# Softmax sums on column tiles: full-width products first and last, four banks in place of two

## What was changed

The four full-width products of a batch stand at the two ends: those of the denominators come first and open their banks (start), the tiles accumulate on them; the values' tiles open their banks and the full-width products of the values come last. Denominators lie in banks 4 and 5 (one for each g), values in banks 6 and 7, where each pair of sums shared a bank before. The readers take two half banks in one instruction. The second norm's transposes go to bank 3 in place of bank 6, and the cross `queries` wait for `exact_quotient` in place of `cross_attention`.

```diff
-                vec.tensor_tensor(o2[:], ps[:, 5, :], rden[:], ALU.mult).then_inc(v_rd, 1)
+                vec.tensor_tensor(o2[:].rearrange("p (g n) -> p g n", g=2), ps[:, 4:6, 0:N], rden[:].rearrange("p (g n) -> p g n", g=2),
+                                  ALU.mult).then_inc(v_rd, 1)
...
-                vec.scalar_tensor_tensor(out=o2[:], in0=ps[:, 4, :], scalar=-1.0, in1=rden[:], op0=ALU.mult, op1=ALU.mult).then_inc(v_o2, 1)
+                vec.scalar_tensor_tensor(out=o2[:].rearrange("p (g n) -> p g n", g=2), in0=ps[:, 6:8, 0:N], scalar=-1.0,
+                                         in1=rden[:].rearrange("p (g n) -> p g n", g=2), op0=ALU.mult, op1=ALU.mult).then_inc(v_o2, 1)
...
-                    low(6, xn2T, NUP, v_xl[1])
+                    low(3, xn2T, NUP, v_xl[1])
...
-                sc.activation(rden[:], ps[:, 5, :], ACT.Ln).then_inc(a_ln, 1)
+                sc.activation(rden[:].rearrange("p (g n) -> p g n", g=2), ps[:, 4:6, 0:N], ACT.Ln).then_inc(a_ln, 1)
...
-                    copy_xn(1, b + 1, 6, xn2T[0], NUP)
+                    copy_xn(1, b + 1, 3, xn2T[0], NUP)
...
                 pe.wait_ge(g_one, b + 1)
+                pe.wait_ge(a_e, exps_until(b, 0))
                 for g in range(2):
-                    o = slice(g * N, (g + 1) * N)
+                    te.matmul(ps[:, 4 + g, 0:N], O2[par][:], expT[:, 0, g, :], start=True, stop=False)
+                for g in range(2):
                     for j in range(NPAIR):
-                        if g == 0:
-                            pe.wait_ge(a_e, exps_until(b, max(2, 1 + j)))
-                        te.matmul(ps[32 * j:32 * j + 32, 5, o], O1[par][:].rearrange("p a i -> p (a i)"), expT[:, 1 + j, g, :],
-                                  start=True, stop=False)
-                    last = te.matmul(ps[:, 5, o], O2[par][:], expT[:, 0, g, :], start=False, stop=True)
+                        if g == 0 and j > 1:
+                            pe.wait_ge(a_e, exps_until(b, 1 + j))
+                        last = te.matmul(ps[32 * j:32 * j + 32, 4 + g, 0:N], O1[par][:].rearrange("p a i -> p (a i)"),
+                                         expT[:, 1 + j, g, :], start=False, stop=True)
                 last.then_inc(p_den, 1)
...
                 for g in range(2):
-                    o = slice(g * N, (g + 1) * N)
                     for j in range(NPAIR):
-                        te.matmul(ps[32 * j:32 * j + 32, 4, o], V1[par][:, g * NPAIR + j].rearrange("p a i -> p (a i)"),
+                        te.matmul(ps[32 * j:32 * j + 32, 6 + g, 0:N], V1[par][:, g * NPAIR + j].rearrange("p a i -> p (a i)"),
                                   expT[:, 1 + j, g, :], start=True, stop=False)
-                    last = te.matmul(ps[:, 4, o], V2[par][:, g * HG:(g + 1) * HG].rearrange("p h i -> p (h i)"), expT[:, 0, g, :],
+                for g in range(2):
+                    last = te.matmul(ps[:, 6 + g, 0:N], V2[par][:, g * HG:(g + 1) * HG].rearrange("p h i -> p (h i)"), expT[:, 0, g, :],
                                      start=False, stop=True)
                 last.then_inc(p_av, 1)
...
-                    transpose_tiles(6, xn2, p_xn[1])
+                    transpose_tiles(3, xn2, p_xn[1])
...
-                    ge(pe, v_o2, b + 1)
+                    ge(pe, v_rd, 2 * b + 2)
                     queries(4, 4, xn2T, v_xl[1], b + 2, p_q2)
```

## The program it belongs to

```python
q = (x @ Wq).reshape(B, N, HEADS, hd).transpose(0, 2, 1, 3)
k = (context @ Wk).reshape(B, M, HEADS, hd).transpose(0, 2, 1, 3)
v = (context @ Wv).reshape(B, M, HEADS, hd).transpose(0, 2, 1, 3)
scores = jnp.einsum('bhid,bhjd->bhij', q, k) * scale
attn = jax.nn.softmax(scores, axis=-1)
out = jnp.einsum('bhij,bhjd->bhid', attn, v)
return out.transpose(0, 2, 1, 3).reshape(B, N, DIM) @ Wo
```

## Baseline

| | before |
|---|---|
| median of 3 executions | 2492.46 us |
| the profiled execution | 2493.15 us |
| its span | 2491.4 us |
| PE, DVE, ACT, POOL busy | 2417.1, 2049.2, 1294.7, 814.9 us |
| from one batch to the next, attention phase | 21.72 us |

### Its profile

The page is one execution under the profiler, slowest core; times in us unless marked ns, Lnnn a source line. Parts: engine busy times, 40 slices in busy tenths (PEclk is TensorE's granted clock), DMA queues, the critical chain, the costliest instruction groups (busy, mean ns, idle before and its releaser), DMA issues. The chain is left out here.

```text
span 2491.4 us, 60018 instructions
## 1 busy us (share of the span) xinstructions
PE 2417.1 (97%) x20282; PEld 1537.7 (62%) x20282; DVE 2049.2 (82%) x3663; ACT 1294.7 (52%) x2063; POOL 814.9 (33%) x1339
## 2 busy tenths in 40 slices
PE   6999999999999999999999889999999899989999
PEld 4676666667766666777666544444444344448888
DVE  6888877888888788888878878888999999986665
ACT  4444444444444444444444457776888744443332
POOL 4444444444444444444444312222554500000000
PEclk9999999999999999999999989999999999999999
DMA  3111111111111111111111057776988799999996
GB/s 100 42 37 41 37 40 36 41 41 41 37 41 37 40 36 41 41 37 40 40 37 36 27 193 266 263 267 221 288 288 287 267 334 303 305 329 330 332 335 250
DMA packets 165020, 361.48 MB, mean 145 GB/s; under 512 B 17387, under 2 KB 57899, under 8 KB 164984
## 3 DMA queue, kind: packets, MB, share of 16 engines
q1 hardware_dynamic: 141128, 293.11, 35.7%
q10 hardware_dynamic: 23856, 67.91, 6.8%
HBM read 184.79 MB, written 176.16 MB: 145 GB/s over the span
## 5 line engine op out<-in xcount | busy, mean ns | idle before, releaser
L1784 PE MATMUL ps<-R,wh 128*128 (+1 forms) x2304 | 697.8, 381 | 7.6 <-DVE R L1477 4.2
L1784 PE MATMUL ps<-R,wl 128*128 (+1 forms) x1152 | 438.4, 381 | 0.0
L1784 PEld LDWEIGHTS ps<-R,wh 128*128 128x128 f16 x2304 | 226.1, 98 | 301.0 <-issue 20.9
L1859 PE MATMUL ps<-wh,R 128*128 128x256 f16 x1536 | 253.8, 274 | 3.7 <-DVE R L1639 3.7
L1859 PE MATMUL ps<-wl,R 128*128 128x256 f16 x768 | 210.4, 274 | 0.0
L796 ACT ACTIVATE expT<-ps 128x512 f32<-128x512 f32 x320 | 170.1, 607 | 63.7 <-PE ps L956 63.3
L595 DVE TENSOR_REDUCE mtile<-ps 128x16 bf16<-128x1280 f32 x128 | 191.0, 1492 | 11.5 <-PE ps L931 11.4
L358 POOL TENSOR_TENSOR ve<-mv,epst 128x2 f32<-128x2 f32 x192 | 38.4, 200 | 495.2 <-DVE mv L499 495.2
L1784 PEld LDWEIGHTS ps<-R,wl 128*128 128x128 f16 x1152 | 113.1, 98 | 129.6 <-issue 1.9
L1731 ACT ACTIVATE uq<-ps,sc 128x1024 int16<-128x1024 f32 x96 | 106.9, 1114 | 141.0 <-PE ps L1784 129.9
L1746 ACT ACTIVATE R<-R 128x1024 f16<-128x1024 int16 x96 | 94.4, 1046 | 155.4 <-PE ps L1859 145.9
(11 more groups left out here) (238 smaller groups left out, 5665.8 us busy)
## 6 DMA issues: line engine op xcount, KB each, us to landing
gate_scratch<-gs ACTq DMA_DIRECT2D x96, 512.0 KB, 3.0
product_scratch<-gs SPq DMA_DIRECT2D x96, 512.0 KB, 4.2
R<-product_scratch SPq DMA_DIRECT2D x96, 512.0 KB, 6.3
gf<-gate_scratch SPq DMA_DIRECT2D x48, 512.0 KB, 4.6
gs<-gate_scratch SPq DMA_DIRECT2D x48, 512.0 KB, 4.7
level_scratch<-gz SPq DMA_DIRECT2D x96, 256.0 KB, 3.2
xf<-level_scratch SPq DMA_DIRECT2D x96, 256.0 KB, 3.4
xin<-in_x SPq DMA_DIRECT2D x64, 256.0 KB, 2.6
```

Of the source, the lines that this page charges most:

```text
L1784: last = te.matmul(o, lhs[:, w, col:col + P], tokens(n, k, part), start=(k == 0 and q == 0), stop=(k == KC - 1 and q == 2))
L1859: last = te.matmul(o, lhs[par][:, c0:c0 + P], rhs[:, 2, w0:w0 + D], start=(k == 0 and q == 0), stop=(k == FT - 1 and q == 2))
```

## Measured

New time over old: 0.9759, so faster.

The kernel after takes 2431.43 us in the median of four executions (2430.17 to 2434.16), the kernel before 2492.39 in four executions beside it: a ratio of 0.9759, 95% interval 0.9742 to 0.9776. The forecast was 2431.

The account below looks back on a forecast made before the run. TensorE was taken as the bound, busy 199.06 of 200 us. Batches 1 to 61 at 0.99 us each, with batch 0, gave 61.2 us; 2493.15 - 61.2 - 0.69 = 2431.3, said as 2431, range 2424 to 2450.

Parts of the forecast that it names:

- The sum of 3.91 us: TensorE's attention block, last transpose pass to L1011: predicted steps total 3.91 us against 4.90 before, gaining 0.99 per batch.
- The step that no row of before showed: TensorE, one float32 tile group to the next at 256 columns: taken as 0.22 us from L976's rows.
- the 52.7 us: Full products' weight loads on TensorE: idle 52.7 us over 128 groups, read as agreeing that second passes wait for weights.
- The thin spot: VectorE before L585, the second norm's low part: predicted ready only 0.18 us before it could go.
- reading two banks costs nothing: Ln, L656 and L663 reading two banks: no charge, bounded at 0 to 0.05 us on each of two DVE steps.
- The ends of the phase: First and last attention batches: gain 0.84 us in batch 0, 0 in 62 and 63, 0.99 in 1 to 61.
- the second rival: DVE becomes the bound, quotient no earlier; gain only L585's idle 0.70 x 61 = 43 us, 2450 us; chance 0.10.
- The 2 us that the prediction left for the clock: Last batch's block, behind a stretch at granted clock 0.76: may fall otherwise, estimated 2 us either way.
- Loads that are not hidden: First rival: successive tile groups' weight loads show, between-group steps 0.33 not 0.22; gain 40 us, 2452 us; chance 0.07.
- DVE as the bound: Second rival: ACT or L506 holds the quotient; gain limited to L585's idle time, 43 us, 2450 us; chance 0.10.
- Extra steps that do not belong to the change of shape: Third rival: the 0.1 steps belong to float32 products after any other weights; nothing gained, 2492 us; chance 0.04.
- Serial accumulating tiles: Fourth rival: tile passes accumulating onto a bank just written at full width run one after another; 2592 us; chance 0.04.

## Review

### Why the prediction was right, and where it missed

**The steps of the block.** The sum of 3.91 us from the last transpose pass to the next stage came out as 3.90 (0.109 + 3 x 0.217 + 0.309 + 0.240 + 6 x 0.216 + 0.329 + 0.320 + 3 x 0.216), and 4.90 became 3.90: 1.00 us per batch for the 0.99 forecast. The step that no row of before showed, tile group to tile group, was 0.216, at the value of L976's rows. On the Trainium skill's rule about weight loads ("TensorE: Matmul & The Clock Gate", Part 3, The mechanism) the trace decides: groups of column tiles that use all row groups follow each other at 0.216, undisturbed, so the loads of these 128x32 weights, 0.110 each, are hidden. The same section of the Trainium skill names a second case, a load into the background weight buffer, which is pulled ahead too; the steps agree with that case, though no row shows where a load goes.

One reading in the prediction was off: the 52.7 us that the full products' loads sat idle, 0.41 for each of 128 groups, stand ahead of the first load of a group (the 0.41 at 801.10), so they belong to the step out of the tiles and not to the second pass. That the second pass waits for its weights holds all the same, by the load that ends at 801.40.

Another rule agrees: the Trainium skill, "TensorEngine Tiling (Array Packing)", Key Properties, says that changing the tiling mode, not just the tile, makes TensorE drain. Here the step ahead of a change is 0.309 or 0.329 for 0.216, and in the kernel without any change of shape every step is 0.216.

**The other engines.** Ln comes 2.26 us after the last transpose pass (800.43 less 798.17) where it came 2.71 after it, 0.45 earlier for 0.46, held by ScalarE's pair values as said. L585 kept 0.16 idle for 0.18. The thin spot was real, and the reduction put into both kernels measured it; but I took the idle time for all of the spare, and with the 0.11 between the low part and PE it was 0.27. That reading two banks costs nothing was not shown by the two rows it was priced from, as a line with a slope and a fixed part fits any two; it came out so, with 0.69 for L656 before and after, and with the period of the new banks in the old order.

**The ends of the phase: here a step failed.** The prediction gave the full 0.99 to batches 1 to 61, 0.84 to batch 0, and nothing to batch 62. From one batch's transposed maxima to the next's, the gains were 0.92 (batch 0), 0.81 (batch 1), 1.00 in each of batches 2 to 59, 0.82 (batch 60), 0.54 (batch 61) and -0.12 (batch 62). In batches 1, 60 and 61 the second rival holds: the normalisation of the second norm waits for POOL, and the quotient stands behind it on DVE. Batch 1, VectorE before:

```profile
80.17 0.74 DVE L506 TENSOR_SCALAR xn<-x,mv,rstd 128x256 f32<-128x256 f32 x2 [1.26 <-POOL rstd L361]
80.82 0.68 DVE L656 TENSOR_TENSOR o<-ps,rden 128x512 f32<-128x512 f32 x1
...
84.37 0.69 DVE L585 SCALAR_TENSOR_TENSOR xn2T<-ps,xn2T 128x512 f16<-128x512 f32 x1 [0.69 <-ACT xn2T L791]
```

And the same batch after, with PE's weight loads for `queries` behind it, which wait for the low part (it is their weights):

```profile
76.28 0.74 DVE L506 TENSOR_SCALAR xn<-x,mv,rstd 128x256 f32<-128x256 f32 x2 [1.27 <-POOL rstd L361]
76.92 0.69 DVE L656 TENSOR_TENSOR o<-ps,rden 128x512 f32<-128x512 f32 x1
...
79.71 0.67 DVE L585 SCALAR_TENSOR_TENSOR xn2T<-ps,xn2T 128x512 f16<-128x512 f32 x1
...
80.44 0.33 PEld L1005 LDWEIGHTS ps<-xn2T,wah 128*128 128x128 f16 x4 [0.29 <-DVE xn2T L585]
```

Before, L656 already followed L506 without idle time, so an earlier Ln could not move it; the train gained only what L585 had idle, 0.69, and the 0.11 on the way to PE: 0.80 for the 0.81 measured. Batch 60 repeats this. In batch 61 L585 had 0.41 idle before and has none after, which with the 0.11 gives 0.52 for the 0.54 measured. The prediction saw this sign (an L656 without idle time) in batches 62 and 63 and did not look for it in the others. The 0.12 of batch 62 arises in its last 2.1 us, in which the granted clock was 0.51 after the change and 1.00 before. Of the 0.93 that batches 1, 60, 61 and 62 lack, 0.66 comes back in batch 0 (0.08) and in 58 batches of 0.01 each. From batch 0 to batch 63 it was 60.97 us (1370.13 to 1309.16) for 61.2, so that the two lie so close is in part luck: two misses in opposite directions.

**The rest of the span.** The profiled spans differ by 59.0 us, not by 60.97. The attention phase began 2.98 earlier, its last batch gave 0.51 back, and the feed-forward phase, whose code is the same, took 4.44 more (1045.15 for 1040.71). Over 3 of those 4.44 lie in two stretches in which the granted clock was 0.50 after the change (the lower of its two levels, 1.2 GHz) and 1.00 before (2.4 GHz). Windows over both, after, and then before at the same distances from the start of the phase (columns as in the earlier trace rows):

```profile
1646.00:1649.00 3.00, 3.00 (x9) 1.04 (x8) 0.77 (x2) 0.00 (x0) 0.00 (x0) 0.50 0.00 0
1922.20:1925.50 3.30, 3.30 (x9) 1.22 (x8) 1.76 (x2) 1.50 (x2) 1.50 (x1) 0.50 0.21 79
...
1709.40:1712.40 3.00, 3.00 (x16) 1.26 (x15) 1.36 (x3) 0.00 (x0) 0.00 (x0) 1.00 0.00 0
1985.60:1988.90 3.30, 3.30 (x17) 1.47 (x16) 3.30 (x4) 3.28 (x3) 0.00 (x0) 1.00 0.33 107
```

PE is busy throughout in all four, and its products step by 0.43 us at the lower level for 0.22 at the higher. In the whole feed-forward phase the lower level was granted for 31.4 us in the profile after and for 23.6 us in the one before. This is not tied to the change: the kernel after, run again, took 1042.5 us there with 25.3 us at the lower level, and over the nine profiles of the experiments, whatever their order of products, the phase took 1039.8 to 1042.5 us with 22.6 to 25.4 us at that level, while the mark of batch 0 lay between 43.4 and 47.2 us. Why the clock fell more often in one execution was not settled. The 2 us that the prediction left for the clock were meant for the end of the attention phase, where batch 62 and the last batch gave back 0.63; the feed-forward phase, to which it gave nothing, moved more. The medians, 60.96 us apart, stand close to the 60.97 of the attention phase.

**The rivals.** Loads that are not hidden: fallen, by the steps of 0.216. DVE as the bound: not in the steady batches, where 0.16 is left; true in batches 1, 60 and 61, and in the kernel without a change of shape. Extra steps that do not belong to the change of shape: fallen, by that same kernel's 0.216 throughout, though 0.10 of a round trip falls only on a float32 product behind the tiles. Serial accumulating tiles: fallen, since the tiles that accumulate and those that overwrite (the new order in the old banks) keep the same steps and period.

### What to carry to other kernels

Count the changes of tile shape on TensorE, price one from the trace's own steps from start to start, and order the products so that all of one shape stand together; a sum may as well begin with its full-width product as end with it, if its bank can stay open. Where tiles must be left, leave them through an f16 product, if one is ready.

Then look at the spare of the engine that follows, not only in one steady batch but in every batch whose rows look different: what stands without idle time before the change can't come earlier by it, and an operation of 0.59 us that was free on VectorE before cost 0.32 afterwards.

### What the runs showed of the hardware that I had not expected

Leaving column tiles costs twice: the last tile step (0.329 to 0.332 for 0.216), whatever follows, and then a second step that depends on the product that follows, 0.320 for 0.216 if it is float32 (its load of 0.19 starts late and is waited for) and 0.226 if it is f16 (a load of 0.10). A round trip into tiles and out to float32 costs 0.33 us in all, out to f16 0.24; moving two f16 products between them brought 0.095 us per batch.
